# Joining a kernel's parts without a drain of GpSimd

## The edit

Five Blocks, which make all seven joins, are opened with `no_gpsimd_drain=True`: at the join GpSimd no longer executes its drain. The other four engines drain as before, and the barrier stays. Nothing else differs.

```diff
@@ moe (ffn0a, ffn0b) @@
-        with nc.Block() as block:
+        with nc.Block(no_gpsimd_drain=True) as block:
```

## The computation

```python
x = L0_attn_x
x = x + 0.5 * _L0_ffn_ref(_layernorm(x), ...)    # 32 experts, 4 for each token, 160 slots each, and a shared one
x = x + _L0_attn_ref(_layernorm(x), ...)         # gated linear attention in chunks of 128, a recurrence over chunks
x = x + 0.5 * _L0_ffn_ref(_layernorm(x), ...)
x = x + 0.5 * _L1_ffn_ref(_layernorm(x), ...)    # 8 experts, 2 for each token, no capacity
x = x + _L1_attn_ref(_layernorm(x), ...)         # time mixing, a scan over the sequence
x = x + 0.5 * _L1_ffn_ref(_layernorm(x), ...)
return x
```

## Where the time went without the edit

| of the profile before | |
|---|---|
| profiled execution, its own time | 1076.56 us |
| its span in the trace | 1074.7 us |
| PE busy | 941.9 us (88%) |
| DVE busy | 713.4 us (66%) |
| ACT busy | 550.2 us (51%) |
| POOL busy | 370.6 us (34%) |
| mean granted clock of PE | 0.946 |

### Profiler output for the unedited kernel

The page is one execution under the profiler, slowest core; times in us unless marked ns, Lnnn a source line. Parts: engine busy times, 40 slices in busy tenths (PEclk is TensorE's granted clock), DMA queues, the critical chain, the costliest instruction groups (busy, mean ns, idle before and its releaser), DMA issues. The chain is left out here.

```text
span 1074.7 us, 17727 instructions
## 1 busy us (share of the span) xinstructions
PE 941.9 (88%) x5414; PEld 583.0 (54%) x5432; DVE 713.4 (66%) x2534; ACT 550.2 (51%) x1066; POOL 370.6 (34%) x452
## 2 busy tenths in 40 slices
PE   6999699997999799989998999938777999994886
PEld 4756566654566467747666666523333455652442
DVE  4678533235887568874797323268987899974885
ACT  6721234333666766669322333236666555544993
POOL 3104778740000122322017887511111356531110
PEclk9999899997999999999899999967889999996998
DMA  9768988863442362113437788756410000000112
GB/s 320 299 229 270 202 201 212 200 143 136 156 157 78 125 239 103 73 55 134 177 73 161 191 223 188 131 194 209 156 40 1 1 0 0 1 1 0 34 46 79
DMA packets 79656, 140.73 MB, mean 131 GB/s; under 512 B 16304, under 2 KB 47392, under 8 KB 77472
## 3 DMA queue, kind: packets, MB, share of 16 engines
q1 hardware_dynamic: 64224, 117.57, 31.7%
q0 software_dynamic: 15360, 22.29, 13.4%
HBM read 82.17 MB, written 58.72 MB: 131 GB/s over the span
## 5 line engine op out<-in xcount | busy, mean ns | idle before, releaser
L737 POOL DMA_INDIRECT ffn_sums<-ffn0a_xT,ffn0a_into x40 | 62.7, 1566 | 18.4 <-issue 10.1
L737 POOL DMA_INDIRECT ffn_sums<-ffn0b_xT,ffn0b_into x40 | 62.5, 1563 | 13.5 <-issue 10.1
L2316 PE MATMUL main_ps_k<-dense_first_xb,main_w 128*128 128x512 bf16 x112 | 39.2, 424 | 16.2 <-ACT ffn1b_silu L2251 7.4
L2741 PE MATMUL main_ps_k<-mixing_first_xk,mixing_wk 128*128 128x512 f32 (+1 forms) x96 | 46.6, 609 | 4.2 <-POOL main_opened_mark L1987 4.2
L1193 DVE TENSOR_TENSOR ffn0b_h<-ffn0b_sg,ffn0b_ps_b 128x160 f32<-128x160 f32 x32 | 10.3, 321 | 53.6 <-ACT ffn0b_sg L1028 53.5
L1193 DVE TENSOR_TENSOR ffn0a_h<-ffn0a_sg,ffn0a_ps_b 128x160 f32<-128x160 f32 x32 | 10.3, 321 | 53.3 <-ACT ffn0a_sg L1028 53.2
L2746 PE MATMUL attn_ps_r<-mixing_first_xr,mixing_wr 128*128 128x512 f32 (+1 forms) x96 | 45.1, 592 | 0.0
L1801 DVE COPY_PREDICATED main_spare<-attn_attend_causal,attn_attend_ps_a 128x1024 f32<-128x1024 int32 x32 | 39.9, 1297 | 7.4 <-issue 5.9
L2756 PE MATMUL attn_ps_y<-mixing_wv,attn_out 128*128 128x256 f32 (+1 forms) x192 | 43.0, 379 | 1.2 <-ACT attn_yn L2698 1.2
L888 PE MATMUL ffn0b_ps_b<-main_x,ffn0b_h 128*32 128x256 f32 (+2 forms) x144 | 43.5, 403 | 0.0
L888 PE MATMUL ffn0a_ps_b<-main_x,ffn0a_h 128*32 128x256 f32 (+2 forms) x144 | 43.5, 403 | 0.0
(11 more groups left out here) (499 smaller groups left out, 2618.3 us busy)
## 6 DMA issues: line engine op xcount, KB each, us to landing
main_spare<-ffn_sums SPq DMA_DIRECT2D x28, 1024.0 KB, 5.4
main_x<-w_experts SPq DMA_DIRECT2D x16, 1536.0 KB, 7.3
ffn_sums<-main_lent SPq DMA_DIRECT2D x36, 512.0 KB, 6.1
ffn_sums<-main_x SPq DMA_DIRECT2D x28, 512.0 KB, 3.8
ffn_rows<-ffn0a_early SPq DMA_DIRECT2D x8, 512.0 KB, 9.3
main_spare<-ffn_sums SPq DMA_DIRECT2D x8, 512.0 KB, 4.4
ffn_rows<-ffn0b_early SPq DMA_DIRECT2D x8, 512.0 KB, 2.9
x_out<-main_x SPq DMA_DIRECT2D x8, 512.0 KB, 2.9
```

Source lines behind the costliest of these rows:

```text
L737: g.indirect_dma_start(out=sums[:, :], out_offset=IndirectOffsetOnAxis(ap=into[:, at, j:j + 1], axis=0), in_=ys[:, n % NY, :], in_offset=N ...
L2316: ins = mm(ps[:], wt[:, k, m * P:(m + 1) * P], xb[:, p, k, :], start=k == 0, stop=k == KD - 1)
L2741: ins = mm(ps_k[0:rows, m % 2], wk[:, k, at:at + rows], xk[:, p, k, :], start=k == 0, stop=k == KD - 1)
```

## Expected

The prediction took the last engine to arrive at each join as the bound, GpSimd at both mixture joins: 1082.04 - 9.9 + 0.3 = 1072.4 us, between 1067.5 and 1077.5, chance 0.83 for faster.

## Timing with the edit

Change in run time: -1.1%.

The changed kernel took 1067.72 us, the median of four runs (1065.83 to 1075.67), against 1082.09 us for the kernel before, run beside it: a ratio of 0.9892, 95% interval 0.9855 to 0.993. That is 7.6 to 15.7 us faster, 11.7 by the ratio. The profiled execution took 1067.35 us, with a span of 1065.2 us where before it was 1074.7.

What follows compares the result with a forecast made beforehand.

Steps and rivals of the forecast that it cites:

- The engine that sets a join is the one whose drain ends last: At both mixture joins (L618) GpSimd ends last; without its drain they open behind VectorE, 4.8 and 5.1 us earlier, 9.9 together.
- The five other joins are worth nothing: Behind the projections GpSimd's drain ends at 343.9 us, ScalarE's at 364.5, so no gain; three later joins alike.
- The projections are bound by TensorE, so an earlier start moves them whole: Behind the first join TensorE is busy 112.71 of 115 us, so an earlier start moves the stage's whole length.
- The sums requested before the second join may still be landing: Behind the second join, sums that VectorE needs may still be landing; 0.3 us taken off the gain.
- The rival: GpSimd's leftover after indirect transfers delays its next instructions at the joins anyway; about 1082 us, chance 0.14 for within 0.5%.

## Looking back

### Why the prediction was right, and where its sizes were off

The main cause: ffn0a and ffn0b are the two parts in which GpSimd issues indirect transfers. At their ends the join, the barrier that all five engines pass, waited for GpSimd's drain, which lasted 7.3 and 6.4 us and ended 4.7 and 5.0 us after VectorE's, the last of the other engines'. Without these two drains the joins opened behind VectorE, 4.7 and 4.95 us sooner. With the drain left out at these two joins alone the kernel took 1071.36 us (ratio 0.9916, 0.9896 to 0.9937); with it left out at the other five alone it gained nothing (1.0035, 1.0004 to 1.0067).

- *The engine that sets a join is the one whose drain ends last.* Right. It gave 4.8 + 5.1 = 9.9 us; the traces show 9.6, since the barrier opens 0.24 us behind VectorE's drain, where about 0.1 had been allowed for. Without GpSimd's drain each other engine executes one more semaphore instruction at a join, and the join opens about 0.06 us later; nothing is gained by that.
- *The five other joins are worth nothing.* Right as to a gain: GpSimd's drain ended there 4.5 us or more before another engine's. (Of these joins the prediction counted three behind the projections; there are four, and the reading holds for each.)
- *The projections are bound by TensorE, so an earlier start moves them whole.* Right, and they were even 1.1 us shorter, since TensorE came back at a higher clock (see the last section). For ffn1a, behind the second join, the prediction gave no such reason. Its length does not follow the join. Where the join of ffn0b waits for the drain, ffn1a took 124.8 us (the kernel before), 127.9 (drain left out at the five other joins) and 128.0 (left out at ffn0a's join alone). Where it opens early, ffn1a took 128.0 (the changed kernel), 126.4 (left out at both mixture joins alone) and 124.9 (executed early).
- *The sums requested before the second join may still be landing; 0.3 us off.* VectorE's second sum behind that join now waits 0.23 us for its transfer, where it did not wait before, so this was of the right size. No run shows that this wait reaches the end.
- *The predicted 1072.4 us against 1067.72 us measured.* The sum was 9.6 us; the medians differ by 14.4, the ratio says 11.7 (7.6 to 15.7). What lies above 9.6 us is not shown to come from the change, and 1067.72 lies only 0.2 us inside the range that was given (1067.5 to 1077.5), which is in part luck. Parts vary as much for no reason that the edits give: ffn1a took between 124.8 and 128.0 us, as said, and VectorE's last operation ahead of the first join started between 238.4 and 243.5 us in the profiles of five kernels that are alike up to there. The kernel with only these two joins' drains left out came out at a ratio of 0.9916, 9.1 us, and the one that executes them early at 0.9914, 9.3 us, both close to the 9.6.
- *The rival, that GpSimd has something left to do after its indirect transfers and its next instructions wait for it whether drained or not.* Half of it was true. Something is left: with the drain left out at ffn0a's join, the next drain, at the join of the projections, took 7.1 us where it had taken 0.98. But GpSimd's next operation does not wait for it: the opening mark of ffn1a came 1.93 us after the operation ahead of the join, where it had come 6.89 us after it. The prediction reasoned as if removing the drain removed its cost; the runs show that the cost passes to the next drain. Where no join has a drain of GpSimd, hardly any of it is met: an execution took 2.09 to 2.17 us more than its span in the trace, and 1.81 to 1.97 us more in every other kernel, so no more than 0.4 us lies behind the last instruction.

The last point was settled by a kernel that removes nothing: with all joins' drains and the barrier as they were and one more drain placed right behind the last scatter of ffn0a and ffn0b, where GpSimd stands idle for 12 us, the early drain took 7.4 to 8.0 us, the join's fell to 0.3 to 1.2 us, and the kernel took 1070.32 us (ratio 0.9914, 0.9881 to 0.9947). So the drain was dear because it was the first after these parts' transfers, and it cost time because of where it stood. That it is the indirect transfers which make it dear is read from where it happens: the dear drains are the first ones after the transfers of ffn0a and ffn0b, the only parts that issue any, while the norms that GpSimd also works out there stand in parts with cheap drains too. No run separates gathers from scatters, or shows whether their number counts.

The scattered data's landing is not what the drain waits for. In the kernel before their median time from issue to landing is 4.9 us and the longest 9.5, and a drain over 100 us after the last scatter (7.1 and 6.4 us) was as long as one about 15 us after it (7.3 and 6.4 us). The Trainium skill, Perfetto Trace Analysis, section "DMA Instruction — SWDGE (GPSIMD)", says that the profiled end of such an instruction is when its last descriptor is generated, not when the data has moved. The trace agrees: the scatters show as 1.56 us of GpSimd each and land 4.9 us after issue. What the drain does in its six microseconds no run here shows.

### What to carry to other kernels

At every join, list the engines' drains by when they end; only the last to end costs time, and its worth is the distance to the second. Where GpSimd issues indirect transfers and then comes late to a join, either leave its drain out, if semaphores already order all that follows, or execute one earlier, in a stretch where it is idle; the two do not differ beyond the intervals here. Left out at one join alone, its cost passes to the next drain, so read the join at which that one stands too. Before a gain larger than the sum is credited to the change, compare how much the parts vary between kernels that do not differ in them.

### What the hardware showed that was not expected

GpSimd's drain is cheap or dear by what went before, not by how long ago: the first after the indirect transfers of ffn0a and ffn0b took 6.4 to 8.0 us wherever it stood, and others took 0.2 to 1.2 us, the wait for a running operation included.

After a shorter stand at a join TensorE can also come back at a higher clock. The first eight transposes behind ffn0a's join (ns min/median/max), before, where TensorE had stood for 7.99 us, and then after, where it had stood for 2.97 us:

```profile
L276 PE MATMUL attn_project_ps_t<-main_con,main_x x8: 421/421/421, 249.2 to 250.7; 128*128 128x128 f32 x8
```

```profile
L276 PE MATMUL attn_project_ps_t<-main_con,main_x x8: 271/272/273, 241.4 to 242.2; 128*128 128x128 f32 x8
```

The granted clock of the first 2.5 us behind the join was 0.50 before, the lower level of 1.2 GHz, and 0.77 after, a mix of both levels. The transposes overlap, so their durations do not add up; from TensorE's first matmul behind the join to the end of the eighth transpose it was 2.30 us before and 1.24 us after. That is 1.06 us less, which is what the projections became shorter. It is no sure part of the gain. In the kernel with the drain left out at both mixture joins alone TensorE had stood for 3.57 us, the transposes took 418 ns each, and the projections took 115.9 us. With the early drain it had stood for 3.21 us, they took 272 ns, and the projections 114.9 us; with the drain left out at ffn0a's join alone it had stood for 3.30 us, they took 271 to 417 ns, and the projections again 114.9 us.
